# Lightning attention with a mixture of experts: the last projection by rows, with squares mid-step and VectorE's weight work beside the gating

### Which function is being tuned?

```python
def _lightning_attn(x, slope_rate, w_qkv, w_gate, w_out, norm_w):
    qkv = silu(einsum('bnf,of->bno', x, w_qkv))          # 16 heads of 128
    ...
    def step(kv, blk):                                    # blocks of tokens
        o_inter = einsum('bhmd,bhde->bhme', qi * q_decay, kv)
        qk = einsum('bhmd,bhnd->bhmn', qi, ki) * diag_decay
        o_intra = einsum('bhmn,bhne->bhme', qk, vi)
        kv_new = block_decay * kv + einsum('bhmd,bhme->bhde', ki * k_decay, vi)
        return (kv_new, o_inter + o_intra)
    ...
    var = mean(out * out, axis=-1, keepdims=True)         # over all heads
    out = norm_w * (out * rsqrt(var + EPS))
    gate = sigmoid(einsum('bnf,of->bno', x, w_gate))
    return einsum('bno,fo->bnf', gate * out, w_out)
...
xn = _layernorm(x, axis=-1)                               # x: 2 x 2048 x 256
x = x + _L0_attn_ref(xn, ...) + _L0_ffn_ref(xn, ...)      # attention + mixture of experts
```

### Which lines change?

The loops of the engines now stop after step 127, and the work of the end is written out. There are three groups of differences:

- The last head's output for superblock 7 is no longer added to `acc`. TensorE turns superblock 7 of `acc` (the other 15 heads) into rows in banks 0 and 1 by matmuls with the identity, with the accumulation left open, and then adds the last head's projection by rows (tokens by features) into the same banks. VectorE reads the sum from there. The second half of the last `acc` projection goes to bank 2, and the last two sums of squares to banks 3 and 5, in place of banks 5 and 6. The gating of the last pair comes ahead of its square on ScalarE.
- In steps 122 to 127, the squares of superblocks 0 to 5 are summed between attention and the second half of the projected output, and each superblock is turned back at the end of the same step instead of in the next. `last_sum` stands early in VectorE's step. There are three buffers `res` instead of two, and the output is stored in halves of two chunks.
- `next_weights` on VectorE (scaling and splitting the next head's weights, in three of eight steps) moves from near the start of a step to just before `gate_o`.

```diff
@@ -96,7 +96,7 @@
...
             sb = sb_in(st)
-            res = [sb(f"res{i}", [P, CH, D]) for i in range(2)]
+            res = [sb(f"res{i}", [P, CH, D]) for i in range(3)]
@@ -495,26 +496,27 @@
...
             def load_last(b):
-                if b < 2:
+                if b < 3:
                     for r in range(2):
                         sp.wait_ge(part2_stored[r], 16 * NT // 2)
                 else:
-                    sp.wait_ge(out_stored[b % 2], 16 * (b // 2))
-                sp.dma_start(res[b % 2][:], part2_grp[b]).then_inc(res_loaded[b % 2], 16)
+                    sp.wait_ge(out_stored[b % 3], 32 * (b // 3))
+                sp.dma_start(res[b % 3][:], part2_grp[b]).then_inc(res_loaded[b % 3], 16)
 
             def store_last(b):
-                sp.wait_ge(final, CH * (b + 1))
-                sp.dma_start(out_grp[b], res[b % 2][:]).then_inc(out_stored[b % 2], 16)
+                for h in range(0, CH, 2):
+                    sp.wait_ge(final, CH * b + h + 2)
+                    sp.dma_start(out_grp[b][:, h:h + 2, :], res[b % 3][:, h:h + 2, :]).then_inc(out_stored[b % 3], 16)
 
             for part in range(LOAD_SLOTS):
                 load_head(1, part)
-            for s in range(SLOTS + 1):
+            for s in range(SLOTS):
                 q0 = 2 * (s - EXPERT0)
                 experts = EXPERT0 <= s < EXPERT1
                 if EXPERT0 < s <= EXPERT1:
                     load_down(q0 + 1)
-                if s > FIRST_OUT + 3:
-                    store_last(s - FIRST_OUT - 4)
+                if s > FIRST_OUT + 2:
+                    store_last(s - FIRST_OUT - 3)
@@ -538,12 +540,12 @@
...
                 if s == FIRST_OUT:
-                    for b in range(2):
+                    for b in range(3):
                         load_last(b)
-                if FIRST_OUT + 4 <= s < FIRST_OUT + 2 + NSB:
-                    load_last(s - FIRST_OUT - 2)
-            for r in range(2):
-                sp.wait_ge(out_stored[r], 16 * NSB // 2)
+                if FIRST_OUT + 4 <= s < FIRST_OUT + 1 + NSB:
+                    load_last(s - FIRST_OUT - 1)
+            for r in range(3):
+                sp.wait_ge(out_stored[r], 32 * len(range(r, NSB, 3)))
@@ -783,6 +785,8 @@
...
                 act.wait_ge(o_mm, j + 1)
+                if j == NSTEP - 1:
+                    act.wait_ge(og_ready, j + 1)
@@ -846,7 +850,10 @@
...
                     high_h(q0 + 1)
-                if attends:
+                if s == NSTEP:
+                    high_og(s - 1)
+                    square_o(s - 1)
+                elif attends:
@@ -1153,7 +1160,9 @@
...
                 dve.wait_ge(tanh_done, j + 1)
-                dve.wait_ge(o2_ready, j + 1)
+                dve.wait_ge(o_mm, j + 1)
+                if j < NSTEP - 1:
+                    dve.wait_ge(o2_ready, j + 1)
@@ -1163,11 +1172,12 @@
...
                 a = acc[:, k, tok(d % NSB)]
+                src = bank[2 if (d, k) == (NSTEP - 2, 1) else 5][:]
                 if d < NSB:
-                    dve.tensor_copy(a, bank[5][:]).then_inc(acc_added, 1)
+                    dve.tensor_copy(a, src).then_inc(acc_added, 1)
                 else:
                     dve.wait_ge(acc_added, KD * (d - NSB) + k + 1)
-                    dve.tensor_tensor(a, a, bank[5][:], ALU.add).then_inc(acc_added, 1)
+                    dve.tensor_tensor(a, a, src, ALU.add).then_inc(acc_added, 1)
@@ -1184,19 +1194,23 @@
...
                 dve.wait_ge(rms_mm, b + 1)
-                dve.tensor_scalar(rmsv[:, b * CH:(b + 1) * CH], bank[6][:, 0:CH], 1.0 / (NH * HD), RMS_EPS,
+                src = bank[(3, 5)[b - NSB + 2] if b >= NSB - 2 else 6][:, 0:CH]
+                dve.tensor_scalar(rmsv[:, b * CH:(b + 1) * CH], src, 1.0 / (NH * HD), RMS_EPS,
                                   ALU.mult, ALU.add).then_inc(rmsv_ready, 1)
 
             def last_sum(b):
-                dve.wait_ge(accT_mm, b + 1)
+                if b < NSB - 1:
+                    dve.wait_ge(accT_mm, b + 1)
                 dve.wait_ge(rms_ready, b + 1)
-                dve.wait_ge(res_loaded[b % 2], 16 * (b // 2 + 1))
+                dve.wait_ge(res_loaded[b % 3], 16 * (b // 3 + 1))
                 for c in range(CH):
-                    o = res[b % 2][:, c, :]
-                    src = bank[6 + c // 2][:, (c % 2) * D:(c % 2 + 1) * D]
+                    o = res[b % 3][:, c, :]
+                    if b == NSB - 1:
+                        dve.wait_ge(last_mm, c // 2 + 1)
+                    src = bank[(0 if b == NSB - 1 else 6) + c // 2][:, (c % 2) * D:(c % 2 + 1) * D]
                     dve.scalar_tensor_tensor(o, src, rms[:, b * CH + c:b * CH + c + 1], o, ALU.mult, ALU.add).then_inc(final, 1)
 
-            for s in range(SLOTS):
+            for s in range(NSTEP):
@@ -1204,12 +1218,13 @@
...
                     add_squares(s - 2)
+                if s > FIRST_OUT + 2:
+                    last_sum(s - FIRST_OUT - 3)
                 if EXPERT0 <= s + 1 < EXPERT1:
...
                     routing(s)
-                next_weights(s)
@@ -1238,23 +1253,35 @@
...
                     decay_queries(s)
-                if s > FIRST_OUT + 2:
-                    last_sum(s - FIRST_OUT - 3)
                 if experts:
                     gated(q0 + 1)
                     low_h(q0 + 1)
+                next_weights(s)
                 if attends:
                     gate_o(s - 1)
                 if delivers:
                     add_out(s - 2, 1)
+                if s >= FIRST_OUT + 2:
+                    mean_squares(s - FIRST_OUT - 2)
                 if attends:
...
                     routing(0)
-                if FIRST_OUT + 2 <= s < SLOTS - 1:
-                    mean_squares(s - FIRST_OUT - 2)
+            update_state(NSTEP - 1)
+            decay_scores(NSTEP - 1)
+            add_squares(NSTEP - 2)
+            last_sum(NSB - 3)
+            gate_o(NSTEP - 1)
+            add_out(NSTEP - 2, 0)
+            low_og(NSTEP - 1)
+            add_squares(NSTEP - 1)
+            add_out(NSTEP - 2, 1)
+            mean_squares(NSB - 2)
+            mean_squares(NSB - 1)
+            last_sum(NSB - 2)
+            last_sum(NSB - 1)
@@ -1404,12 +1431,13 @@
...
                 pe.wait_ge(ogl_ready, d + 1)
-                pe.wait_ge(acc_added, KD * d + f)
+                pe.wait_ge(acc_added, KD * d + (f if d < NSTEP - 2 else 0))
                 cols_ = slice(WC + f * P, WC + (f + 1) * P)
                 lh, ll = wh[h % 2][:, cols_], wl[h % 2][:, cols_]
-                pe.matmul(bank[5][:], lh, ogh[:], start=True, stop=False)
-                pe.matmul(bank[5][:], lh, ogl[:], start=False, stop=False)
-                pe.matmul(bank[5][:], ll, ogh[:], start=False, stop=True).then_inc(out_mm, 1)
+                dst = bank[2 if (d, f) == (NSTEP - 2, 1) else 5][:]
+                pe.matmul(dst, lh, ogh[:], start=True, stop=False)
+                pe.matmul(dst, lh, ogl[:], start=False, stop=False)
+                pe.matmul(dst, ll, ogh[:], start=False, stop=True).then_inc(out_mm, 1)
@@ -1460,14 +1488,43 @@
...
                 pe.wait_ge(ssq_added, FIRST_OUT + b + 1)
-                pe.wait_ge(final, CH * b)
+                if b < NSB - 2:
+                    pe.wait_ge(final, CH * b)
+                elif b == NSB - 2:
+                    pe.wait_ge(state_step, updates_before(NSTEP - 1, CH - 1))
+                else:
+                    pe.wait_ge(acc_added, KD * (NSTEP - 2) + 1)
+                dst = bank[(3, 5)[b - NSB + 2] if b >= NSB - 2 else 6][:, 0:CH]
                 for c in range(CH):
                     t = b * CH + c
-                    mm = pe.matmul(bank[6][:, c:c + 1], ssq[:, t * P:(t + 1) * P], ones[:], start=True, stop=True)
+                    mm = pe.matmul(dst[:, c:c + 1], ssq[:, t * P:(t + 1) * P], ones[:], start=True, stop=True)
                 mm.then_inc(rms_mm, 1)
 
+            def earlier_heads():
+                pe.wait_ge(q_silu, NSTEP)
+                pe.wait_ge(tanh_done, NSTEP)
+                pe.wait_ge(acc_added, KD * (NSTEP - NSB))
+                for c in range(CH):
+                    t = (NSB - 1) * CH + c
+                    for k in range(KD):
+                        o = (c % 2) * D + k * P
+                        pe.matmul(bank[c // 2][:, o:o + P], acc[:, k, t * P:(t + 1) * P], ident[:], start=(c % 2 == 0 and k == 0), stop=False)
+
+            def last_head():
+                pe.wait_ge(ogl_ready, NSTEP)
+                h = NH - 1
+                rh, rl = wh[h % 2][:, WC:WC + D], wl[h % 2][:, WC:WC + D]
+                for c in range(CH):
+                    dst = bank[c // 2][:, (c % 2) * D:(c % 2 + 1) * D]
+                    pe.matmul(dst, ogh[:, ch[c]], rh, start=False, stop=False)
+                    pe.matmul(dst, ogl[:, ch[c]], rh, start=False, stop=False)
+                    mm = pe.matmul(dst, ogh[:, ch[c]], rl, start=False, stop=(c % 2 == 1))
+                    if c % 2:
```

(30 more changed lines are left out.)

### What did one profiled run look like?

How to read it: one execution, slowest core, us unless ns; L and a number is a source line. 1 busy time by engine, 2 the same in 40 slices (tenths; PEclk the granted TensorE clock), 3 DMA queues, 4 the chain that set the end, 5 groups by cost and what they waited for, 6 DMA issues and landing times.

```text
span 1725.2 us, 34847 instructions
## 1 busy us (share of the span) xinstructions
PE 1675.6 (97%) x11733; PEld 1540.1 (89%) x11733; DVE 1293.5 (75%) x2597; ACT 801.3 (46%) x1491; POOL 682.7 (40%) x922
## 2 busy tenths in 40 slices
PE   6989999999999999999999999999999999999997
PEld 5777889998999998999999989999999999999996
DVE  6666588888877776777777767768888888886666
ACT  4444453433345555555555555553434343434331
POOL 2333056556545454554545544523232324210011
PEclk9999999999999999999999999999999999999999
DMA  7899434444479999899999989954453535331234
GB/s 252 287 309 304 160 125 154 132 137 139 147 219 278 289 283 278 274 288 289 275 281 273 292 256 281 289 164 138 126 154 116 153 114 153 117 120 51 73 104 135
DMA packets 295535, 345.40 MB, mean 200 GB/s; under 512 B 39488, under 2 KB 239168, under 8 KB 295360
## 3 DMA queue, kind: packets, MB, share of 16 engines
q1 hardware_dynamic: 215360, 179.54, 35.2%
q0 software_dynamic: 41472, 113.30, 21.8%
q10 hardware_dynamic: 38528, 50.34, 8.2%
HBM read 190.19 MB, written 152.85 MB: 199 GB/s over the span
## 4 chain that ended last, share of the span: by engine, by line
PE 85%; issue 7%; DVE 3%; POOL 3%; ACT 1%; DMA 1%; SPq 0%; DVEq 0%; POOLq 0%
PE bank L1355 7%; PE bank L1356 7%; PE bank L1357 7%; PE bank L1398 7%; PE bank L1337 7%; PE bank L1335 7%; PE bank L1336 7%; PE bank L1381 6%; PE bank L1401 6%; PE bank L1389 6%; PE bank L1421 5%; PE bank L1410 3%; PE bank L1412 3%; PE bank L1411 3%; POOL xn L578 2%
## 5 line engine op out<-in xcount | busy, mean ns | idle before, releaser
L1356 PE MATMUL bank<-wl,xh 128*128 128x256 f32 x1024 | 289.1, 282 | 0.0
L1355 PE MATMUL bank<-wh,xh 128*128 128x256 f32 x1024 | 289.1, 282 | 0.0
L1357 PE MATMUL bank<-wh,xl 128*128 128x256 f32 x1024 | 289.0, 282 | 0.0
L634 POOL DMA_DIRECT2D xsT<-rows_turned x384 | 211.0, 556 | 143.2 <-DMA rows_turned<-xz 74.3
L761 ACT ACTIVATE kv<-bank 128x512 f32<-128x512 f32 x256 | 153.1, 598 | 210.8 <-PE bank L1357 207.7
L656 POOL DMA_INDIRECT yk<-slot_y,pos x128 | 130.9, 1023 | 264.0 <-DVE xr L1101 181.7
L1335 PE MATMUL bank<-xh,wh 128*128 128x512 f32 x512 | 208.8, 408 | 0.0
L1337 PE MATMUL bank<-xh,wl 128*128 128x512 f32 x512 | 202.4, 395 | 0.0
L1336 PE MATMUL bank<-xl,wh 128*128 128x512 f32 x512 | 201.9, 394 | 0.0
L1398 PE MATMUL bank<-sm,kv 128*128 128x128 f32 x1024 | 194.7, 277 | 2.7 <-DVE sm L1121 2.6
L1355 PEld LDWEIGHTS bank<-wh,xh 128*128 128x128 f32 x1024 | 193.4, 189 | 3.3
(11 more groups left out here) (182 smaller groups left out, 3901.1 us busy)
## 6 DMA issues: line engine op xcount, KB each, us to landing
keys_turned<-kz SPq DMA_DIRECT2D x127, 256.0 KB, 3.4
kT_by_group<-keys_turned SPq DMA_DIRECT2D x508, 64.0 KB
slot_x<-zeros ACTq DMA_DIRECT2D x8, 3072.0 KB, 11.3
xs<-slot_x POOLq DMA_DIRECT2D x96, 256.0 KB, 5.1
we<-wexp_in SPq DMA_DIRECT2D x192, 128.0 KB, 4.1
wd<-expert_down_split SPq DMA_DIRECT2D x192, 128.0 KB, 4.1
rows_turned<-xz POOLq DMA_DIRECT2D x96, 256.0 KB, 4.3
xsT<-rows_turned POOLq DMA_DIRECT2D x384, 64.0 KB, 3.9
```

Of the source, the lines that this page charges most:

```text
L634: pool.dma_start(xsT[q % 2][b * TB:(b + 1) * TB, :, :, :].rearrange("p a k j -> p a (k j)"), xz_back[q % 4, b]).then_inc(xsT_loaded[q % 2] ...
L1355: pe.matmul(dst, lh, rh, start=(k == 0), stop=False)
L1356: pe.matmul(dst, lh, rl, start=False, stop=False)
L1357: mm = pe.matmul(dst, ll, rh, start=False, stop=(k == KD - 1))
```

### What were the times without the change?

| | |
|---|---|
| time, median of 3 runs | 1727.39 us (1724.92 to 1727.89) |
| profiled execution: time / span | 1726.95 us / 1725.2 us |
| PE busy | 1675.6 us, 97% of the span |
| VectorE (DVE) busy | 1293.5 us, 75% |
| ScalarE (ACT) busy | 801.3 us, 46% |
| GpSimd (POOL) busy | 682.7 us, 40% |
| chain that ended last | PE 85%, issue 7%, DVE 3%, POOL 3%, ACT 1%, DMA 1% |
| mean granted TensorE clock | 0.994 |

### What happened to the run time?

Change in run time: -0.48%.

The changed kernel takes 1720.13 us (median of 7 runs, 1713.40 to 1723.65); the kernel before, run beside it, takes 1727.89 us. The ratio is 0.9952, with a 95% interval of 0.9933 to 0.9972: faster by 0.5%, or 7.8 us (4.8 to 11.6 by the interval).

A forecast was written before the change was run, and what follows sets the result against it. TensorE was taken to bound the kernel, busy 1675.6 of 1725.2 us. Final sums 4.0 us less and stores 0.6 us less gave -4.6 us, less 0.4 for unseen releases; weight work and squares 0: 1723.2 us, range 1720.5 to 1726.5.

The forecast's parts named there:

- the end of the program: After the last pair's scores, where engines wait for one another: 4.6 us less, of which 0.4 us is taken off.
- the move of the weight work: Weight scaling and splitting moved beside the gating on VectorE: gains 0, with 1 us either way.
- The way to a slower kernel that was named: Weight split, about 1.2 us, delays gating, tanh and next values in 15 steps, 0.3 us or more each: about 1729 us.
- The squares in the middle of a step: Squares and turning back in steps 122 to 127: the same instructions in another order, counted as 0.
- unseen releases: Allowance of 0.4 us taken off the summed gain of 4.6 us, for releases the forecaster had not seen.
- VectorE's final sums: Last two on VectorE, 1.66 us each, run back to back, ending about 1717.8 instead of 1721.8: 4.0 us less.
- The root of superblock 7: GpSimd's root at the end, counted as 1.4 us, ready near 1715.5.
- The stores by halves: Storing halves takes perhaps 0.6 us from the 3.4 us behind VectorE's final sums.
- waits for shared banks: TensorE's wait for the shared bank at the end, 0.9 us, is gone.
- the last turning back: TensorE's last turning back at the end, 1.97 us on the path, is gone.
- The projection by rows: TensorE's end: earlier heads (about 1.9 us) fill the wait for the sum of squares; last head's rows done near 1716.
- The gating ahead of the square: Last pair's gating no longer waits for ScalarE's square (0.7 us) and starts near 1709.1.

### Why was the prediction wrong?

The forecast had the direction right and the size too small: it expected the end of the program to give 4.2 us and the move of the weight work nothing, and so 1723.2 us, with 1720.5 us as the lower end of its range; the kernel gained 7.8 us and took 1720.13 us. The main cause of the gain is the end of the program. From the last tanh of the gate to the end it shrank from 22.7 to 16.4 us, 5.5 us net of the 0.9 us of squares that now come earlier. In that stretch TensorE waited 4.4 us in six waits before and 0.2 us in one after, and its clock no longer falls while it has work. With the weight work put back alone, so that only the end and the steps just ahead of it are changed, the kernel took 1721.25 us against 1728.18 us before, ratio 0.9972 (0.9951 to 0.9992).

Two terms of the forecast's sum were too small. The end gave 5.5 us and not 4.2 us, and the weight work, put at 0, gave 2.9 us outside the expert steps. The time lies only 0.4 us outside the range, less than the runs spread, so that it fell outside at all is in part chance.

**The term for the weight work was mis-sized: 0 was forecast, with 1 us either way.** It rested on the reading that TensorE waits only 2.6 us for VectorE's scores, and on VectorE being idle ahead of the gating. The 2.6 us were the row of the matmuls. The row of the weight loads, on the same page, said 8.3 us (in 20 waits), and the run with the work moved has 4.0 us. Matmuls overlap and their recorded ends are modelled, so a short wait between them is partly covered; the weight loads show it. The Trainium skill says the like of busy time (Perfetto Trace Analysis, Identifying the Most-Contended Engine): the matmuls' busy share is no good measure of how near TensorE is to its peak, because pipelined instructions look smaller, and it names the busy share of the weight loads among the better ones. Of the waits the traces here show it: the matmul rows gave 2.6 us in all, and the move saved 2.9 us outside the expert steps, more than the whole of them.

The move pays ahead of the expert steps above all. Steps 0 to 27 fell from 298.3 to 296.0 us with the move alone, steps 76 to 119 from 464.7 to 464.1 us. In most of steps 0 to 27 VectorE also routes the tokens; that this is why the move pays there was not tested. In the expert steps the weight loads never waited for the scores, before or after. With the loads of expert weights cut to the first two pairs, where TensorE has no wait for expert data, the move gave 3.9 us (1715.11 to 1711.17 us, 4 runs each).

**How much of this reaches the time of the full kernel stays open.** Moved alone, it measured 1.000 (0.9984 to 1.0015) and 0.999 (0.9972 to 1.0009), which is what the forecast said. Between the changed kernel and the one with the weight work put back, the medians differ by 1.8 us (1719.49 and 1721.25 us), and their intervals overlap. The 48 expert steps, with 9 to 14 us of waits for data, spread from 648.2 to 655.3 us between executions with the move and from 649.0 to 652.2 us without. That they give part of the 2.9 us back is likely, as the gain is seen in every trace around them and not in the time, but the traces are too few to show it.

**The way to a slower kernel that was named did not come about.** It was the weight split delaying the gating, its tanh and the next values, by 0.3 us or more in 15 steps, to about 1729 us; 0.3 us each would have made only 1727.7 us. With the expert loads cut, the step that holds the large split is slower by 0.12 to 0.14 us in five of the six expert heads, and the next one faster by 0.26 to 0.29 us; in the sixth the two are +0.4 and -0.6 us. In steps 0 to 27 the same two steps gain 0.4 to 1.0 us together, and after step 80 they hardly move, but for one step that is 0.2 us slower.

**The squares in the middle of a step, also put at 0, were not measured by themselves.** With them put back, a store that blocked the queue ahead of the keys made the end longer (117.3 us from step 120 on, against 108.8 us).

**The end: the chain was right, and its gain was counted 0.9 us too small.** The forecast was 4.6 us, less 0.4 us for unseen releases; the traces show 5.5 us. In its pieces:

- VectorE's final sums ended 19.3 us after the last tanh before and 13.7 us now, 4.7 us net of the squares' shift; 4.0 us was forecast. The steps of that chain were each counted a little long. Counted from the last tanh, with the 0.9 us added, the gating started at 6.4 us (forecast 6.6), the last head's squares were summed on VectorE at 9.0 us (9.6), the last rows were done at 12.8 us (13.5) and the final sums at 14.6 us (15.3). The root of superblock 7, counted as 1.4 us, took 1.0 us. The stores by halves gave 0.8 us (3.4 to 2.6 us from the last sum to the end), where 0.6 us was forecast.
- Of the waits for shared banks the forecast named one, the 0.9 us ahead of the last projection. The trace of before has five waits for a bank that VectorE had still to read, 3.6 us in all, and the changed kernel has none. Not all of them were on the path, and how much is due to the banks and how much to the new order was not separated. With the last head projected by columns, putting back the shared banks and the order they force made the end 7.8 us longer (24.7 against 16.9 us). That is more than the whole 6.4 us between before and after: about 4 us of it is the clock, which fell 9.7 us after the last tanh instead of 15.1, and 1.5 us is a wait that the kernel before does not have. For the kernel before, an estimate is what the other pieces leave: 5.5 us less 0.8 (stores), 0.9 (clock), 0.5 (rows) and 0.4 (gating), or some 3 us for free banks and the new order together.
- The clock was not named in the forecast. In the end of before, the granted clock is 0.50 from 1717.6 us on, which is 1.2 instead of 2.4 GHz, and the last turning back takes 1.97 us; with extra transposes in TensorE's waits the clock stayed at 1.00, that turning back took 1.09 us, and the end fell from 22.7 to 21.8 us. The forecast counted the 1.97 us of that turning back as gone, so it took the clock's 0.9 us in without knowing it. The Trainium skill describes a clock that follows how busy TensorE has recently been (TensorE: Matmul & The Clock Gate, Part 1); the trace agrees, with waits of 1.5, 0.9 and 0.6 us ahead of the fall, and no fall before TensorE's last work where they were filled.
- The projection by rows, which the forecast treated as a main piece, is worth 0.5 us (16.9 us by columns with free banks).
- The gating ahead of the square was counted as 0.7 us and is worth 0.4 us (16.8 us with the square first).

The allowance of 0.4 us for unseen releases went the wrong way: the new end ran faster than the chain that was counted, and not slower.

### What carries over to other kernels?

Read TensorE's waits in the rows of its weight loads, not of its matmuls, before calling another engine's work free. Where a pipelined kernel drains, first give the last pieces buffers of their own and order the work so that TensorE has no wait: here that was worth some 3 us, as an estimate, and a cleverer form of the last product 0.5 us. Waits there cost twice when TensorE's clock falls behind them (0.9 us here, about 4 us in the variant with shared banks). Cut a trace into stretches that repeat between executions: they show a gain of 0.5 us from one execution, where a part that spreads by 7 us hides 3 us from a dozen timed runs of the whole.

### What did the runs show of the hardware?

- Of a program of 1720 us, the stretches without expert data repeat between executions within about 0.2 us (steps 0 to 27 took 296.0 or 296.1 us in all nine executions with the weight work moved and full loads, and 298.3 to 298.5 us in the three without the move), and nearly all of the spread comes from the first phase (196.0 to 200.4 us) and the expert steps (648.2 to 655.3 us). The end of the changed kernel repeated too (16.4 us in three executions), the end of the kernel before did not.
- A fall of TensorE's clock at the end depends on more than the kernel: in five executions with the end of the kernel before, the clock fell 11.5, 15.1, 15.5, 16.1 and 16.1 us after the last tanh, and the end took 23.7, 22.7, 22.7, 22.2 and 22.2 us. No wait of TensorE in that stretch was longer than 1.5 us.
- Stores of 256 KB by one queue landed 2.2 us after their issue when they left 0.8 us apart, and the last of three that left within 0.9 us took 2.7 us. Finishing the arithmetic 0.7 us sooner gained nothing there.
- A store that waits for a late result holds up the next one of its queue: with the final sums late in a step, the store of the keys was issued 6.4 us after they were ready, and TensorE waited 3.4 us for them.
- With 188 of 192 loads of each kind of expert weight left out, the expert steps fell by 12.6 us, 3.5 us more than the recorded waits for data.
